# Expert feed-forward in 64-row blocks paired in TensorE's two column halves, 20 slots in place of 23

### What is the reference?

```python
router_logits = x @ router_w.T
topk_vals, topk_ids = jax.lax.top_k(router_logits, 1)
gate = jax.nn.sigmoid(topk_vals)
xs = x * gate
for e in range(8):
    h = silu_mul(xs @ w_gate_up[e])          # 256 -> 2 x 512, SiLU(g) * u
    routed += where(topk_ids == e, h @ w_down[e], 0)   # 512 -> 256
shared = silu_mul(x @ shared_gate_up) @ shared_down
ffn = routed + shared
x = x + recurrence * silu(ffn)
```

### What was edited?

The unit of the experts becomes 64 rows. Every expert owns one block of 64 rows, and 15 overflow blocks of 64 rows take what goes beyond (row numbers: own blocks lie behind the overflow blocks). A TensorE slot may now hold two products side by side: one of 64 rows whose results go to partitions 0 to 63, and another of 64 rows, with its own weights, whose results go to partitions 64 to 127. Slots 0 to 2 hold the first halves of shared tiles 0 to 5, two per slot; slot 3 is shared tile 7; slots 4 to 18 hold the overflow blocks in the lower half and, in the upper half, the second halves of shared tiles 0 to 5 (blocks 0 to 5), nothing (block 6), or the own rows of the eight experts (blocks 7 to 14); slot 19 is shared tile 6. The slot numbers of the recurrence move to earlier ones. The last expert block is now in the last slot but one, its down product stands between the gate and the up products of the last slot, and all but one tile of the feed-forward are put together after it; one of the five last pieces is finished by GpSimd. Smaller parts: the first loads of the input are of 1, 2, 2 and 3 tiles and not of 2 each, the clearing of the scatter buffer is issued a little later and is smaller, and all gated rows are made before the first scatter.

```diff
@@ -18,7 +18,10 @@
 FSCALE = float(HD) ** -0.5
 W_IN = QL + KVL + ROPE + NH
 FF, E = 512, 8
-NBLK = NT + E - 1
+H = P // 2
+NBLK = TOK // H - 1
+NROWS = NBLK * H + E * H
+NFREE = -(-NROWS // P)
 FX = DK * 2 * FF + (FF // P) * D
 T1 = S + 1
 BIG = 3.0e38
...
         xbT = [rope_feat[:, k, :] for k in range(2)]
         roneh = routing[:, 0:NT * E].rearrange("p (t e) -> p t e", e=E)
         upto = routing[:, NT * E:].rearrange("p (t e) -> p t e", e=E)
         rl = MB[:, 3072 + 6 * RW:3072 + 6 * RW + NT * E].rearrange("p (t e) -> p t e", e=E)
...
         no_keys = RB[:, 2048:3072]
         zeros = no_keys[:, 0:D]
 
 
-        A0 = 5
-        M = NT + NBLK
+        A0 = 4
+        M = A0 + NBLK + 1
+        LASTB = M - 2
+        FIRST_OWN = NBLK - E
         EARLY = 4
-        CUM, SCAN, SUM, MEAN, SQUARE, BACK = 4, 10, 12, 13, 15, 17
-        LAST = ((0, 2), (2, 2), (4, 1), (5, 1), (6, 1), (7, 1))
-        is_block = lambda m: A0 <= m < A0 + NBLK
-        LASTB = A0 + NBLK - 1
-        downs_in = lambda m: () if m < 2 or m == LASTB + 2 else (LASTB - 1, LASTB) if m == LASTB + 1 else (m - 2,)
-        blocks_in = lambda m: (m + 2 - A0,) if A0 - 2 <= m < A0 + NBLK - 2 else ()
-        tile_of = lambda m: m if m < A0 else m - NBLK
+        CUM, SCAN, SUM, MEAN, SQUARE, BACK = 4, 9, 10, 11, 13, 15
+        LAST = ((0, 2), (2, 2), (4, 2), (7, 1), (6, 1))
+        BESIDE = 1
+        is_block = lambda m: A0 <= m <= LASTB
+        blocks_in = lambda m: (0, 1) if m == A0 - 1 else (m + 2 - A0,) if A0 <= m < A0 + NBLK - 2 else ()
+        rows_bank = lambda k: B7 if k else BT[(A0 - 1) % 2]
+        halves = lambda m: (2 * m, 2 * m + 1) if m < A0 - 1 else None
+        tile_of = lambda m: 7 if m == A0 - 1 else 6
+        second = lambda k: "shared" if k < FIRST_OWN - 1 else "own" if k >= FIRST_OWN else None
+        live = lambda k: P if second(k) == "own" else H
+        rows_landed = lambda k: sum(16 * (2 if second(j) == "own" else 1) for j in range(k % 2, k + 1, 2))
+        FIRST = ((0, 1), (1, 3), (3, 5), (5, 8))
         BG, BU, BT, BD, B7 = (0, 1), (2, 3), (4, 5), 6, 7
-        down_bank = lambda m: B7 if m == M - 2 else BD
+        down_bank = lambda m: B7 if m == M - 1 else BD
 
         block = ctx.enter_context(nc.Block())
...
@@ -357,8 +368,8 @@
             eng = sp_
             x_v = a["x"].rearrange("(t p) d -> p t d", p=P)
             load = lambda s, dst, src: eng.dma_start(dst, src).then_inc(sem(s), 16)
-            for h in range(4):
-                load(f"s_x{h}", x_res[:, 2 * h:2 * h + 2, :], x_v[:, 2 * h:2 * h + 2, :])
+            for h, (lo, hi) in enumerate(FIRST):
+                load(f"s_x{h}", x_res[:, lo:hi, :], x_v[:, lo:hi, :])
             kview = lambda w: w.rearrange("(k p) c -> p k c", p=P)
             load("s_win", w_in[:, :, :], kview(a["w_in"]))
             load("s_wnope", w_nope, a["w_nope"].rearrange("h p c -> p h c"))
...
@@ -444,7 +456,10 @@
                 else:
                     eng.wait_ge(sem("s_xbT"), k - 1)
                     eng.wait_ge(sem("s_row"), k - 1)
-                eng.dma_start(xb[k % 2], sorted_rows[k * P:(k + 1) * P, :]).then_inc(sem(f"s_xb{k % 2}"), 16)
+                own = (k - FIRST_OWN) * H + NBLK * H
+                eng.dma_start(xb[k % 2][0:H], sorted_rows[k * H:(k + 1) * H, :]).then_inc(sem(f"s_xb{k % 2}"), 16)
+                if second(k) == "own":
+                    eng.dma_start(xb[k % 2][H:P], sorted_rows[own:own + H, :]).then_inc(sem(f"s_xb{k % 2}"), 16)
             for k in range(OB):
                 eng.wait_ge(sem(f"s_ob{k}"), all_stored(k))
             eng.wait_ge(sem("s_hout"), 1)
...
@@ -700,22 +730,29 @@
             dve.wait_ge(sem("s_gate_exp"), 1)
             link(tsc(small[:, 19, :], small[:, 18, :], 1.0, None, ALU.add))
             tell(nc.vector.reciprocal(small[:, 20, :], small[:, 19, :]), "s_gate")
-            k_rows(1)
-
-            link(tsc(small[:, 21, :], iota[:, 0:E], float(P), None, ALU.mult))
+            k_rows(4)
+
+            steps = small[:, 29:31, :].rearrange("p a t -> p (a t)")
+            tsc(steps, iota[:, :], float(H), float(H), ALU.mult, ALU.add)
+            link(tsc(small[:, 31, :], iota[:, 0:E], float(H), float(NBLK * H - 1), ALU.mult, ALU.add))
             dve.wait_ge(sem("s_rank"), 1)
             rank = ps[:, BD, 0:NT * E].rearrange("p (t e) -> p t e", t=NT)
+            each = lambda v: v.unsqueeze(1).broadcast_to([P, NT, E])
             link(nc.vector.tensor_copy(small[:, 22, :], ps[:, BD, NT * E:NT * E + E]))
-            link(tt(rtmp[:, 0:E, :], small[:, 22, :].unsqueeze(2).broadcast_to([P, E, E]),
-                    small[:, 21, :].unsqueeze(1).broadcast_to([P, E, E]), ALU.is_gt))
-            link(nc.vector.tensor_reduce(small[:, 23, :], rtmp[:, 0:E, :], X, ALU.add))
+            over = rtmp[:, :, :].rearrange("p a b -> p (a b)").rearrange("p (e j) -> p e j", e=E)
+            link(tt(over, small[:, 22, :].unsqueeze(2).broadcast_to([P, E, 16]), steps.unsqueeze(1).broadcast_to([P, E, 16]), ALU.is_gt))
+            link(nc.vector.tensor_reduce(small[:, 23, :], over, X, ALU.add))
             link(nc.vector.tensor_tensor_scan(small[:, 24, :], ones[:, 0:E], small[:, 23, :], 0.0, op0=ALU.mult, op1=ALU.add))
             link(tt(small[:, 25, :], small[:, 24, :], small[:, 23, :], ALU.subtract))
-            link(tsc(small[:, 25, :], small[:, 25, :], float(P), -1.0, ALU.mult, ALU.add))
-            link(tt(rl[:, :, :], rank, small[:, 25, :].unsqueeze(1).broadcast_to([P, NT, E]), ALU.add))
+            link(tsc(small[:, 25, :], small[:, 25, :], float(H), float(-H - 1), ALU.mult, ALU.add))
+            link(tt(small[:, 25, :], small[:, 25, :], small[:, 31, :], ALU.subtract))
+            tt(rl[:, :, :], rank, each(small[:, 31, :]), ALU.add)
+            link(nc.vector.scalar_tensor_tensor(rpos[:, :, :], rank, float(H), each(small[:, 25, :]), ALU.is_gt, ALU.mult))
+            link(tt(rl[:, :, :], rl[:, :, :], rpos[:, :, :], ALU.add))
             tell(tt(rl[:, :, :], rl[:, :, :], roneh[:, :, :], ALU.mult), "s_rank_used")
             link(nc.vector.tensor_reduce(small[:, 26, :], rl[:, :, :], X, ALU.add))
             nc.vector.tensor_copy(pos_i[:, :], small[:, 26, :]).then_inc(sem("s_pos"), 1)
+            k_rows(5)
 
             link(tt(rtmp[:, :, :], small[:, 24, :].unsqueeze(1).broadcast_to([P, 16, E]),
                     iota[:, :].unsqueeze(2).broadcast_to([P, 16, E]), ALU.is_le))
...
@@ -741,21 +778,28 @@
                 dve.wait_ge(sem("s_down"), m + 1)
                 if m + 2 in (MEAN, SQUARE):
                     dve.wait_ge(sem("s_tot"), 1 if m + 2 == MEAN else 2)
+                copy = nc.vector.tensor_copy
                 if not is_block(m):
-                    if m == 3:
-                        dve.wait_ge(sem("s_scat0"), 64)
-                    dst = y[:, tile_of(m), :]
+                    if m in (0, 2):
+                        dve.wait_ge(sem(f"s_scat{m // 2}"), 64)
+                    if halves(m):
+                        for h, t in enumerate(halves(m)):
+                            last = copy(y[0:H, t, :], ps[h * H:(h + 1) * H, BD, 0:D])
+                    else:
+                        last = copy(y[:, tile_of(m), :], ps[:, BD, 0:D])
                 else:
                     k = m - A0
                     if k >= OB:
                         dve.wait_ge(sem(f"s_ob{k % OB}"), 16 * (k // OB))
-                    dst = ob[k % OB][:, 0:D]
-                nc.vector.tensor_copy(dst, ps[:, BD, 0:D]).then_inc(sem("s_acc"), 1)
+                    last = copy(ob[k % OB][0:live(k), 0:D], ps[0:live(k), BD, 0:D])
+                    if second(k) == "shared":
+                        last = copy(y[H:P, k, :], ps[H:P, BD, 0:D])
+                last.then_inc(sem("s_acc"), 1)
 
 
             def row_numbers(k):
-                dve.wait_ge(sem(f"s_xb{k % 2}"), 16 * (k // 2 + 1))
-                nc.vector.tensor_copy(row_i[:, k:k + 1], xb[k % 2][:, D:RW]).then_inc(sem("s_row"), 1)
+                dve.wait_ge(sem(f"s_xb{k % 2}"), rows_landed(k))
+                nc.vector.tensor_copy(row_i[0:live(k), k:k + 1], xb[k % 2][0:live(k), D:RW]).then_inc(sem("s_row"), 1)
 
             N = NB * T1 * D
 
...
@@ -829,31 +873,31 @@
                             ALU.add), "s_hback_used")
                     variance(k, x2)
 
+            for m in range(M - 1):
+                early_piece(m)
+                inner_rows(m)
+                for k in blocks_in(m):
+                    row_numbers(k)
+                if m >= 2:
+                    out_rows(m - 2)
+                if 1 <= m <= EARLY:
+                    inner_turned(m - 1)
+                piece(m)
+            out_rows(M - 3)
+            early_piece(M - 1)
+            out_rows(M - 2)
...
+
             def with_routed(t, tiles):
                 v = slice(t, t + tiles)
                 dve.wait_ge(sem(f"s_gathered{t // 2}"), 16)
                 tell(tt(y[:, v, :], y[:, v, :], routed[:, v, :], ALU.add), "s_ffn")
 
```

(251 more changed lines are left out.)

14 lines of the change are left out of this document (7 added, 7 removed).

### What did one profiled run look like?

How to read it: one execution, slowest core, us unless ns; L and a number is a source line. 1 busy time by engine, 2 the same in 40 slices (tenths; PEclk the granted TensorE clock), 3 DMA queues, 4 the chain that set the end, 5 groups by cost and what they waited for, 6 DMA issues and landing times.

```text
span 460.9 us, 8155 instructions
## 1 busy us (share of the span) xinstructions
PE 438.6 (95%) x2408; PEld 297.3 (64%) x2408; DVE 312.4 (68%) x1050; ACT 265.2 (58%) x677; POOL 196.3 (43%) x275
## 2 busy tenths in 40 slices
PE   3999998999999999999999999999799999999995
PEld 2775555666766766777777778754465666666654
DVE  5099688677678678889889885865464267323767
ACT  2453616667767766778787863268942267336113
POOL 2059338768877758651111000137601473232220
PEclk9999999999999999999999999999899999999999
DMA  8891270658658110010000004899400011110023
GB/s 273 209 281 44 48 204 12 91 89 99 91 81 105 46 27 22 2 47 1 4 1 1 2 2 165 276 393 395 142 22 24 26 45 46 47 46 24 23 82 125
DMA packets 35786, 42.17 MB, mean 91 GB/s; under 512 B 10176, under 2 KB 29760, under 8 KB 35232
## 3 DMA queue, kind: packets, MB, share of 16 engines
q1 hardware_dynamic: 34496, 38.58, 32.3%
q0 software_dynamic: 1104, 3.02, 1.8%
q10 hardware_dynamic: 144, 0.07, 0.1%
HBM read 27.22 MB, written 6.04 MB: 72 GB/s over the span
## 4 chain that ended last, share of the span: by engine, by line
PE 72%; DVE 10%; DMA 5%; ACT 4%; issue 4%; POOL 3%; SPq 2%; DVEq 0%; ACTq 0%; POOLq 0%
PE ps L1625 14%; PE ps L1643 7%; PE ps L236 7%; PE ps L1517 6%; PE ps L229 6%; PE ps L1284 5%; PE ps L228 5%; PE ps L1407 4%; PE ps L1356 3%; PE ps L1320 3%; DMA R<-R 2%; PE ps L1297 2%; PE ps L1454 2%; POOL sorted_rows L983 2%; ACT MB L280 2%
## 5 line engine op out<-in xcount | busy, mean ns | idle before, releaser
L270 POOL TENSOR_SCALAR MB<-MB,ri 128x128 f32<-128x128 f32 (+1 forms) x128 | 69.3, 553 | 34.2 <-DVE ri L262 33.7
L280 ACT ACTIVATE MB<-MB,mx 128x128 f32<-128x128 f32 (+1 forms) x128 | 57.1, 447 | 46.2 <-DVE mx L247 46.0
L280 ACT ACTIVATE R<-R,mx 128x128 f32<-128x128 f32 (+1 forms) x128 | 50.6, 447 | 12.2 <-DVE mx L247 11.9
L247 DVE CUSTOM_DVE_ANT_0 MB<-ps,tables 128x128 f32<-128x128 f32 (+1 forms) x128 | 40.3, 352 | 23.8 <-PE ps L229 23.6
L1625 PE MATMUL ps<-EXP,rope_feat 128*128 x120 | 54.1, 594 | 0.0
L732 DVE TENSOR_TENSOR MB<-MB,ps 128x512 f32<-128x512 f32 x23 | 15.8, 686 | 49.4 <-ACT MB L1256 28.1
L1256 ACT ACTIVATE MB<-ps 128x512 f32<-128x512 f32 x23 | 13.7, 597 | 60.7 <-PE ps L1625 60.6
L247 DVE CUSTOM_DVE_ANT_0 R<-ps,tables 128x128 f32<-128x128 f32 (+1 forms) x128 | 40.3, 354 | 7.8 <-PE ps L229 7.5
L256 DVE COPY EXP<-ps 128x384 f32<-128x384 f32 x80 | 43.7, 548 | 1.8 <-PE ps L236 1.8
L1625 PEld LDWEIGHTS ps<-EXP,rope_feat 128*128 128x128 f32 x120 | 22.5, 190 | 23.8 <-issue 23.4
L1021 POOL DMA_INDIRECT token_rows<-MB,row_i x15 | 16.6, 1106 | 49.8 <-DVE MB L753 49.3
(11 more groups left out here) (256 smaller groups left out, 1021.3 us busy)
## 6 DMA issues: line engine op xcount, KB each, us to landing
EXP<-in_w_gu SPq DMA_DIRECT2D x8, 1024.0 KB, 13.0
R<-R SPq DMA_DIRECT2D x64, 64.0 KB, 2.0
EXP<-in_w_dn SPq DMA_DIRECT2D x8, 512.0 KB, 12.3
EXP<-in_w_nope SPq DMA_DIRECT2D x1, 2048.0 KB, 10.9
EXP<-in_w_o SPq DMA_DIRECT2D x1, 2048.0 KB, 13.1
EXP<-xn SPq DMA_DIRECT2D x16, 128.0 KB, 4.6
EXP<-EXP SPq DMA_DIRECT2D x16, 128.0 KB, 4.8
MB<-sorted_rows SPq DMA_DIRECT2D x15, 128.5 KB, 2.0
```

The lines of the kernel that those rows point to most:

```text
L247: last = nc.vector.tensor_tensor_reduce(out=c.scr[l % c.scr_depth][:, lo:hi], in0=ps[:, c.banks[u % c.depth], lo:hi], in1=mask[:, lo:hi], ...
L270: last = nc.gpsimd.tensor_scalar(v[:, lo:hi], v[:, lo:hi], ri[:, at, k + q:k + q + 1], 1.0, ALU.mult, ALU.mult)
L280: last = nc.scalar.activation(c.prob[l % c.prob_depth][:, lo:hi], c.scr[l % c.scr_depth][:, lo:hi], ACT.Exp, bias=c.least(l, q), scale=-1. ...
```

### How fast was the old version?

| what | value |
|---|---|
| median of three runs | 462.59 us |
| profiled execution, its own time | 463.57 us |
| span of the profile | 460.9 us |
| TensorE busy | 438.6 us, 95% of the span |
| VectorE, ScalarE, GpSimd busy | 68%, 58%, 43% |
| TensorE in the chain that ended last | 72% of the span |

### What was predicted before the run?

The prediction took TensorE to bound the kernel in the expert slots, running without a gap. Slots, pairs, end, recurrence and early gains summed as 462.6 - 17.5 + 7.5 + 4 + 1 - 2 = 455.6 us, range 448.5 to 464.

### What happened to the run time?

Change in run time: +1.2%.

The changed kernel took 467.4 us (median of four runs, 466.43 to 469.75) against 462.36 us before: 1.0116 of the time before, 95% interval 1.0071 to 1.0161. It is slower, where a gain of 7 us was forecast.

What follows compares the result with a forecast made beforehand.

Steps and rivals of the forecast that it cites:

- the recurrence: Forecast term for the recurrence's steps in fewer slots: they may hold TensorE for 1 us.
- the end: Forecast term after the last expert block: its scatter, the gathers and most additions come behind it, some 4 us more.
- the pairs: Forecast term for 17 paired slots, eight pairs each: 136 pairs give back 7 to 11 us, taken as 7.5.
- A slot that goes away: Forecast term in the expert slots: each slot removed saves 5.82 us if the others keep their length; three save 17.5 us.
- The case put forward for a slower kernel: In paired slots: 64-column pairs overlap less well, each costs 0.2 us, 27 us come back, about 475 us; slower overall 0.13.
- About 2 us come back: Forecast term before the expert slots: a shorter wait for the first sorted rows and an earlier first load, about 2 us.

### Why was the prediction wrong?

The change took 467.4 us for 462.4, where 455.6 was forecast. The main cause is a second chain of work: the recurrence, whose steps on ScalarE, VectorE and GpSimd are bound to the slots of TensorE's loop and were spread over 22 slots before. In 20 slots they come too close to one another; TensorE waits for them and then works for some 5 us at a granted clock of 0.50, the 1.2 GHz level. Leaving the middle of the recurrence out (exponentials, scans, logarithm), beside the last scatter, brought slot 11 from 13.1 us back to 6.2 and took 7.6 us more off the time. The second cause is the end, where the last expert block's rows are now scattered and gathered behind TensorE's work: without that scatter the changed kernel took 463.7 us. With both left out it took 457.35 us, 0.9873 of the kernel before. That is near the forecast, but with this work not done at all. Set against the forecast, from the trace, the recurrence cost some 9 us for 1, the end some 9.5 for 4, and the pairs 5 for 7.5; that is 11 of the 11.8 us by which the time was off.

Point by point:

- "A slot that goes away is worth 5.82 us, three are worth 17.5 us." For TensorE's own work that nearly held: its busy time fell by 7.3 us, from 438.6 to 431.3, though the pairs' extra, some 5 us, and two stretches of work at half clock, some 2 us each, are in it. But a slot was also time for the other engines, which the sum left out.
- "Seventeen slots hold pairs of 64-row products that overlap, and give back 7 to 11 us, say 7.5." The mechanism was right and the size somewhat high. The two halves of a pair start 0.01 us apart, and an undisturbed paired slot took 6.12 us for 5.82: 0.30 us, or about 5 us for seventeen. The Trainium skill says in "TensorE: Matmul & The Clock Gate", Part 3, that matmuls at different places of the array run concurrently; the trace agrees, with the 0.01 us. The case put forward for a slower kernel, pairs that do not overlap, did not happen; the kernel was slower for another reason.
- "The recurrence, in fewer slots, may hold TensorE for 1 us." This is the step that failed. It was given 1 us and cost about 9: 7.0 us in slot 11 (13.08 for 6.12) and some 2 at the way back to rows of tokens in slots 15 and 16. In slot 11 TensorE waited 4.57 us for a VectorE copy, and the down product behind it, at the 1.2 GHz level, took 3.61 us for 1.83. VectorE was late because it waited 4.15 us for ScalarE's exponentials and then needed 6.8 us for the scans, all ahead of the next slot's copies. Of the 6.8 us some 2 went by until a GpSimd subtraction in progress had ended; in a run with the scan a slot later, behind that subtraction, the scans took 4.78. Moving the subtraction alone was not tried. In the kernel before, moving this one step of VectorE a slot earlier made it 7.3 us slower (469.17 us), with nothing else of the change.
- It isn't a slip in one slot number. With the scan given its slot back and the later steps pushed on, slot 11 was at 6.12 us, but TensorE waited 4.37 us in slot 15 for the recurrence's last exponential, again with half the clock behind it, and the time stayed at 467.96 us. With seven scans left out, the sum and mean behind them became the late ones, and only 3.2 us came back. In these two layouts the chain from the exponentials to the way back is too long for the slots that are left; a layout that starts the chain earlier was not tried.
- "The end gets about 4 us longer." Against the 17.5 us counted for three slots it cost some 9.5, and this term was mis-sized too. From slot 15 to the end the span lost 4.8 us where three slots less would take off 17.5; of the 12.6 us between, about 1.2 are four paired slots at 0.30 and about 2 the way back of the recurrence (two slots of 7.75 and 7.18 us for 6.12, less two times 0.43 for its transposes, which the kernel before had too). The rest belongs to the end. The prediction saw that the gathers lose their cover and priced it too low: two of the three slots that went stood behind the last expert block and had covered its scatter and the gathers. From the end of that block's down product to the end of the span 18.6 us pass, and before 19.0, so that these two slots brought almost nothing. Of the 9.5 us, 3.7 are shown: they went when the last block's scatter was left out. Another 1.9 us can be read from rows but were not tested by a run: two VectorE instructions of 512 columns took 1.64 and 1.63 us while GpSimd worked on its own piece, where the same instructions took 0.69 before. The remaining 4 us are not broken down. TensorE's two longer waits there (1.47 and 0.69 us) do not count among them: they come after the last block's down product, and by then the chain that ended last has left TensorE.
- "About 2 us come back at the first sorted rows and the first load." Not shown. The loop started at 308.9 us for 311.0 in the two profiles, but at 308.9 to 310.8 in all traces of the changed kernel and its variants, and at 309.7 to 311.0 in those of the kernel before and its variants: the ranges overlap. The wait of 2.31 us for the first sorted rows is gone, but TensorE now waits 0.93 and 1.38 us for VectorE in the same slots.

### What carries over to other kernels?

Where several engines run different work in the slots of one loop, taking slots away takes time from all of them: before a slot is counted as a gain, add up the longest chain on the other engines, from where it can start to where TensorE needs its end, and set it against the slots that stay. Ask also where the slots go away: those behind the last step that feeds the end cover that end, and taking them brings little (here 0.4 us for two slots). A wait of 4 to 5 us on TensorE cost here about 2 us more than its length, since the work behind it ran at half the clock.

### What did the hardware show that was not expected?

VectorE instructions with two operands in SBUF that began inside a GpSimd arithmetic instruction ended about as late as if they had begun at its end. A multiplication of 512 columns took 1.64 us where it began 0.22 us after a GpSimd multiplication of 1.31 us, and 0.69 us alone; it ended 0.55 us after GpSimd's. The eight scans of the recurrence took 6.77 us in the changed kernel, where they began inside a GpSimd subtraction, and ended 4.66 us after it; where they stood a slot later, without GpSimd arithmetic beside them, they took 4.78 us. In the kernel before, with the scan moved a slot earlier, they took 8.33 us and ended 4.65 us after the subtraction. So moving a piece of the end to GpSimd held up the pieces on VectorE beside it. The Trainium skill has this in "SBUF — State Buffer", "Who interferes with whom": a VectorE instruction with two SBUF inputs contends with a GpSimd instruction that reads SBUF. The trace agrees, with 1.64 us for 0.69.

Pairs with different weights in the two column halves cost almost nothing in fp32: four pairs of 512 columns took 3.48 us, and four pairs of 256 columns 1.83 us where four full matmuls took 3.44 and 1.73. The transposes behind a pair took 0.81 us for 0.65, which is half of what a paired slot costs more.
